# State-space powers of a vision tower: real and imaginary part in one tile, one operand of each VectorE operation in PSUM

## The diff under test

Real and imaginary part share one tile (q, u, w), so that a doubling takes four operations: a product of both parts with the real part of q, one with the imaginary part, and two sums. ScalarE copies each q into PSUM, and the first product is written to PSUM (`by_re`), the second to SBUF (`by_im`); so each of the four operations has one operand in PSUM. The first three doublings are done for all 128 heads at once, the others by quarters, the last in two halves of a quarter. GpSimd's steps are joined in the same manner and stay in SBUF. The products of the stage use two PSUM banks in turn in place of eight, the class token shares one more, and its operations stand at other places between the doublings. The table sets of ScalarE are loaded by hand: one set for exponential and logarithm, one for silu, one for gelu.

```diff
+        bank_pair = [ctx.enter_context(nc.psum_tensor(f"bank{i}", [P, 1024], F32)) for i in range(4)]
+        bank = [bank_pair[i // 2][:, (i % 2) * 512:(i % 2 + 1) * 512] for i in range(8)]
...
+            q = [sa(f"q{i}", [P, 2, HP]) for i in range(7)]
+            q_apart = [bank[k // 2][:, k % 2 * 2 * HP:(k % 2 + 1) * 2 * HP].rearrange("p (r h) -> p r h", r=2) for k in range(6)]
+            u_t = sa("u_t", [P, 1024])
+            by_re, by_im = bank_pair[2], u_t
+            K_BANKS, CLS_A, CLS_B = (bank[3], bank[6]), bank[7][:, 0:256], bank[7][:, 256:512]
... (ScalarE)
+                table_set(SET_EXP_LN)
+                nc.scalar.activation(bq[:, 0, :], b_re, ACT.Copy, scale=2.0)
+                nc.scalar.activation(bq[:, 1, :], b_im, ACT.Copy, scale=-2.0)
+                nc.scalar.activation(bq[:, 2, :], b_re, ACT.Copy, scale=-2.0).then_inc(bq_ready, 1)
+                for k in range(6):
+                    act.wait_ge(pow_done, k + 1)
+                    ins = nc.scalar.activation(q_apart[k], q[k][:, :, :], ACT.Copy)
+                ins.then_inc(q_copied, 1)
... (VectorE)
+                def grow(k, at, heads):
+                    m, hs = 1 << k, slice(at, at + heads)
+                    qr = q_apart[k][:, 0, hs].unsqueeze(1).unsqueeze(3).broadcast_to([P, 2, heads, m])
+                    qi = q_apart[k][:, 1, hs].unsqueeze(1).unsqueeze(3).broadcast_to([P, 2, heads, m])
+                    t0 = by_re[:, 0:2 * heads * m].rearrange("p (r h m) -> p r h m", r=2, h=heads)
+                    t1 = by_im[:, 0:2 * heads * m].rearrange("p (r h m) -> p r h m", r=2, h=heads)
+                    v.tensor_tensor(t0, u[:, :, hs, 0:m], qr, ALU.mult)
+                    step(v.tensor_tensor(t1, u[:, :, hs, 0:m], qi, ALU.mult))
+                    v.tensor_tensor(u[:, 0, hs, m:2 * m], t0[:, 0], t1[:, 1], ALU.subtract)
+                    return v.tensor_tensor(u[:, 1, hs, m:2 * m], t0[:, 1], t1[:, 0], ALU.add)
+                dve.wait_ge(q_copied, 1)
+                for k in range(3):
+                    step(grow(k, 0, HP))
                 for hq in range(4):
-                    for k in range(6):
-                        v.tensor_tensor(t0, u_re[:, hs, 0:m], qr, ALU.mult)
-                        step(v.tensor_tensor(t1, u_im[:, hs, 0:m], qi, ALU.mult))
-                        step(v.tensor_tensor(u_re[:, hs, m:2 * m], t0, t1, ALU.subtract))
-                        v.tensor_tensor(t0, u_re[:, hs, 0:m], qi, ALU.mult)
-                        step(v.tensor_tensor(t1, u_im[:, hs, 0:m], qr, ALU.mult))
-                        ins = v.tensor_tensor(u_im[:, hs, m:2 * m], t0, t1, ALU.add)
+                    at = hq * HQ
+                    for i, (k, first, heads) in enumerate(((3, at, HQ), (4, at, HQ), (5, at, HQ // 2), (5, at + HQ // 2, HQ // 2))):
+                        ins = grow(k, first, heads)
... (GpSimd, for b in 1 to 3)
-                        step(g.tensor_tensor(t0, wr, pr, ALU.mult))
-                        step(g.tensor_tensor(t1, wn, pi, ALU.mult))
-                        step(g.tensor_tensor(w_re[:, hs, b, :], t0, t1, ALU.add))
-                        step(g.tensor_tensor(t0, wn, pr, ALU.mult))
-                        step(g.tensor_tensor(t1, wr, pi, ALU.mult))
-                        ins = g.tensor_tensor(w_ni[:, hs, b, :], t0, t1, ALU.subtract)
+                        g.tensor_tensor(t0[:, :, :, :], w[:, :, hs, b - 1, :], pr, ALU.mult)
+                        step(g.tensor_tensor(t1[:, :, :, :], w[:, :, hs, b - 1, :], pi, ALU.mult))
+                        g.tensor_tensor(w[:, 0, hs, b, :], t0[:, 0, :, :], t1[:, 1, :, :], ALU.add)
+                        ins = g.tensor_tensor(w[:, 1, hs, b, :], t0[:, 1, :, :], t1[:, 0, :, :], ALU.subtract)
... (TensorE)
-                    if hb == 3:
-                        pe.wait_ge(cls_done, upto("logit_sb"))
+                        wait(pe, k_evac, 2 * hb + half - 1)
-                                o = bank[half * 4 + hb][32 * q:32 * q + 32, s * NA:(s + 1) * NA]
+                                o = K_BANKS[half][32 * q:32 * q + 32, s * NA:(s + 1) * NA]
+                transpose_xt()
+                logit()
... (ScalarE, each group of the mamba stage)
+                    if n == turn["silu"][0]:
+                        table_set(SET_SILU)
...
+                    if n == turn["silu"][1]:
+                        table_set(SET_EXP_LN)
```

More of the change, by code:

```diff
@@ L60, in sems, with table_set @@
             return [sem(n) for n in names.split()]
-        bank = [ctx.enter_context(nc.psum_tensor(f"bank{i}", [P, 512], F32)) for i in range(8)]
+        SET_EXP_LN, SET_SILU, SET_GELU = "natural_log_exp_and_others", "silu_and_others", "gelu_and_others"
+        def table_set(which):
+            nc.scalar.preload_act_table_set(which)
+        bank_pair = [ctx.enter_context(nc.psum_tensor(f"bank{i}", [P, 1024], F32)) for i in range(4)]
+        bank = [bank_pair[i // 2][:, (i % 2) * 512:(i % 2 + 1) * 512] for i in range(8)]
         k_scr = nc.dram_tensor("k_scr", (8, P, 512), F32).ap()
@@ L103, in vit_tower_kernel @@
             tmp = [sa(f"tmp{i}", [P, HP]) for i in range(8)]
-            q_re = [sa(f"q_re{i}", [P, HP]) for i in range(7)]
-            q_im = [sa(f"q_im{i}", [P, HP]) for i in range(7)]
+            HQ = HP // 4
+            q = [sa(f"q{i}", [P, 2, HP]) for i in range(7)]
+            q_re, q_im = [t[:, 0, :] for t in q], [t[:, 1, :] for t in q]
+            q_apart = [bank[k // 2][:, k % 2 * 2 * HP:(k % 2 + 1) * 2 * HP].rearrange("p (r h) -> p r h", r=2) for k in range(6)]
             q_t = [sa(f"q_t{i}", [P, HP]) for i in range(3)]
[L107 to L113, removed]
+            u = sa("u", [P, 2, HP, NA])
+            w = sa("w", [P, 2, HP, NB, NSEQ])
+            bq = sa("bq", [P, 3, HP])
+            u_t = sa("u_t", [P, 1024])
+            by_re, by_im = bank_pair[2], u_t
+            w_t = [sa(f"w_t{i}", [P, 2, HQ, NSEQ]) for i in range(2)]
+            K_BANKS, CLS_A, CLS_B = (bank[3], bank[6]), bank[7][:, 0:256], bank[7][:, 256:512]
             k_sb = sa("k_sb", [P, 8, 512])
@@ L144, in upto @@
                 return steps.index(name) + 1
-            ld_s4, ld_c, s4_exp, pow_step, u_step, w_step, pow64, u_done, w_done, k_bank, k_evac, k_store = sems(
-                "ld_s4 ld_c s4_exp pow_step u_step w_step pow64 u_done w_done k_bank k_evac k_store")
+            ld_s4, ld_c, s4_exp, bq_ready, pow_done, q_copied, pow_step, u_step, w_step, pow64, u_done, w_done, k_bank, k_evac, k_store = sems(
+                "ld_s4 ld_c s4_exp bq_ready pow_done q_copied pow_step u_step w_step pow64 u_done w_done k_bank k_evac k_store")
             BANKS = [half * 4 + hq for hq in range(4) for half in range(2)]
@@ L190, in evacuate @@
                     act.wait_ge(k_bank, i + 1)
-                    nc.scalar.activation(k_sb[:, i, :], bank[BANKS[i]][:, :], ACT.Copy).then_inc(k_evac, 1)
+                    nc.scalar.activation(k_sb[:, i, :], K_BANKS[i % 2], ACT.Copy).then_inc(k_evac, 1)
                 a = nc.scalar.activation
+                table_set(SET_SILU)
                 act.wait_ge(cls_done, upto("xnt"))
-                a(xnt[:, :, :], bank[3][:, 0:L].rearrange("p (j t) -> p j t", j=KL), ACT.Copy).then_inc(cls_done, 1)
+                a(xnt[:, :, :], CLS_A[:, 0:L].rearrange("p (j t) -> p j t", j=KL), ACT.Copy).then_inc(cls_done, 1)
                 act.wait_ge(cls_done, upto("inproj"))
-                a(xin_cls[:, :], bank[7][:, 0:KD], ACT.Copy).then_inc(cls_done, 1)
+                a(xin_cls[:, :], CLS_B[:, 0:KD], ACT.Copy).then_inc(cls_done, 1)
                 act.wait_ge(cls_done, upto("xin"))
-                a(zs[:, :], bank[7][:, KD:2 * KD], ACT.Silu).then_inc(cls_done, 1)
+                a(zs[:, :], CLS_B[:, KD:2 * KD], ACT.Silu).then_inc(cls_done, 1)
                 act.wait_ge(cls_done, upto("conv"))
                 a(xc[:, :], cv[:, :], ACT.Silu).then_inc(cls_done, 1)
+                table_set(SET_EXP_LN)
+                evacuate(0)
+                evacuate(1)
                 act.wait_ge(cls_done, upto("v"))
@@ L207, in _ @@
                 a(lw[:, :], uu[:, :], ACT.Ln, bias=1.0).then_inc(cls_done, 1)
-                for i in range(6):
+                for i in range(2, 8):
                     evacuate(i)
                 act.wait_ge(cls_done, upto("xtt"))
-                a(xnt[:, :, :], bank[3][:, 0:L].rearrange("p (j t) -> p j t", j=KL), ACT.Copy).then_inc(cls_done, 1)
+                a(xnt[:, :, :], CLS_A[:, 0:L].rearrange("p (j t) -> p j t", j=KL), ACT.Copy).then_inc(cls_done, 1)
                 act.wait_ge(cls_done, upto("logit"))
-                a(logits[:, 16, :], bank[7][:, 0:NE], ACT.Copy).then_inc(cls_done, 1)
-                evacuate(6)
-                evacuate(7)
+                a(logits[:, 16, :], CLS_B[:, 0:NE], ACT.Copy).then_inc(cls_done, 1)
             @block.vector
@@ L241, in _ @@
                 step(v.reciprocal(rec, den))
```

(109 more changed lines are left out.)

## The computation

```python
dtA = (-exp(inv_A_real) + 1j * A_imag) * exp(log_dt)[:, None]      # 256 heads x 64 states
dA = (1 + dtA / 2) / (1 - dtA / 2)
V = exp(log(dA)[:, :, None] * arange(256))                          # powers 0..255 of dA
K = 2 * einsum('chn,hnl->chl', C * B[None], V).real                 # C is the input x, 8 x 256 x 64
h = concatenate([cls_tok, K], axis=1)
h = h + mamba(layernorm(h))                                         # silu, softplus, scan over time
h = h + experts(layernorm(h))                                       # top 2 of 8, gelu
```

## The kernel as it stood

| | us |
|---|---|
| median of 3 runs (lowest, highest) | 1133.35 (1131.73, 1133.49) |
| the profiled execution, its time | 1134.34 |
| its span | 1132.5 |

### Its profile

The page is one execution under the profiler, slowest core; times in us unless marked ns, Lnnn a source line. Parts: engine busy times, 40 slices in busy tenths (PEclk is TensorE's granted clock), DMA queues, the critical chain, the costliest instruction groups (busy, mean ns, idle before and its releaser), DMA issues. The chain is left out here.

```text
span 1132.5 us, 18970 instructions
## 1 busy us (share of the span) xinstructions
PE 780.5 (69%) x5998; PEld 703.1 (62%) x5998; DVE 884.4 (78%) x1549; ACT 514.0 (45%) x1124; POOL 686.3 (61%) x750
## 2 busy tenths in 40 slices
PE   0423343777878768878686687664238999999997
PEld 0413232656677556766575566653127999999997
DVE  7899821999999999999999999995584654565652
ACT  0100014685585657565766666541005433344431
POOL 4956513566585675866756757662335576776763
PEclk9995565989889889698998999987658999999999
DMA  3000010000000100100001000000212333424220
GB/s 130 6 14 20 20 57 1 29 1 1 23 25 1 47 4 11 38 1 26 23 3 47 1 10 29 1 19 1 93 41 95 101 98 118 131 80 125 95 61 27
DMA packets 36574, 46.85 MB, mean 41 GB/s; under 512 B 14118, under 2 KB 27324, under 8 KB 36226
## 3 DMA queue, kind: packets, MB, share of 16 engines
q1 hardware_dynamic: 29570, 33.07, 9.0%
q0 software_dynamic: 6912, 12.66, 3.7%
HBM read 33.57 MB, written 11.81 MB: 40 GB/s over the span
## 5 line engine op out<-in xcount | busy, mean ns | idle before, releaser
L906 DVE TENSOR_TENSOR_SCAN hs<-da,h,bank 128x256 f32<-128x256 f32 x512 | 339.2, 722 | 11.3 <-PE bank L1017 8.9
L1033 PE MATMUL bank<-ident,hs 128*128 128x128 f32 x1024 | 166.7, 311 | 124.2 <-DVE yt L921 109.9
L1033 PEld LDWEIGHTS bank<-ident,hs 128*128 128x128 f32 x1024 | 132.2, 160 | 156.7 <-DVE hs L906 120.6
L780 ACT ACTIVATE da<-dt,neg_a 128x256 f32<-128x256 f32 x512 | 214.8, 500 | 1.8 <-issue 1.6
L687 POOL TENSOR_SCALAR bx<-dtxt,bc 128x512 f32<-128x512 f32 x256 | 186.2, 746 | 13.5 <-ACT dtxt L861 10.4
L1017 PE MATMUL bank<-ident,bx 128*128 128x128 f32 x1024 | 158.8, 307 | 2.9 <-POOL bx L687 2.9
L1568 PE MATMUL bank<-w2s,hts 128*112 128x256 f32 x1152 | 140.1, 281 | 12.0 <-DVE hts L1422 10.6
L1568 PEld LDWEIGHTS bank<-w2s,hts 128*112 128x112 f32 x1152 | 135.6, 175 | 14.0 <-issue 14.0
L1017 PEld LDWEIGHTS bank<-ident,bx 128*128 128x128 f32 x1024 | 141.3, 163 | 3.9 <-POOL bx L687 3.1
L921 DVE SCALAR_TENSOR_TENSOR yt<-bank,bc,yt 128x512 f32<-128x512 f32 x176 | 123.5, 727 | 2.2 <-PE bank L1033 2.2
L1557 PE MATMUL bank<-xes,w1s 128*128 128x322 f32 (+1 forms) x768 | 117.9, 315 | 1.2 <-DVE xes L1401 1.2
(11 more groups left out here) (243 smaller groups left out, 1273.3 us busy)
## 6 DMA issues: line engine op xcount, KB each, us to landing
w<-in_c_fc SPq DMA_DIRECT2D x8, 1024.0 KB, 5.1
w<-in_c_proj SPq DMA_DIRECT2D x8, 1024.0 KB
k_scr<-k_sb SPq DMA_DIRECT2D x8, 256.0 KB, 2.8
k_in<-k_scr SPq DMA_DIRECT2D x64, 32.0 KB, 2.2
x_res<-xn SPq DMA_DIRECT2D x8, 256.0 KB, 2.3
k_res<-k_in SPq DMA_DIRECT2D x8, 256.0 KB, 2.3
out<-h SPq DMA_DIRECT2D x8, 256.0 KB, 2.4
xt_scr<-xt SPq DMA_DIRECT2D x8, 256.0 KB, 2.3
```

Of the source, the lines that this page charges most:

```text
L780: ins = a(da[:, n % 4, k, :], dt[:, s, k, :], ACT.Exp, scale=neg_a[:, k, n:n + 1])
L906: ins = v.tensor_tensor_scan(hs[:, n % 2, k, :], da[:, n % 4, k, :], bank[2 * (n % 2) + k // 2][:, (k % 2) * GT:(k % 2 + 1) * GT], h0[:, k ...
L1033: last = nc.tensor.transpose(bank[4 + c][:, k * P:(k + 1) * P], hs[:, n % 2, k, c * P:(c + 1) * P], ident[:, :])
```

## Expected

VectorE was taken to bound the first stage: from 18.2 us, 7.1 + 54.4 + 9.5 + 1 us put the last power near 90 us, gaining about 47 us; table loads add 2.5, about 50 in all: 1084 us, range 1076 to 1098.

## On the chip

The edit saved 3.7% of the run time.

| | before | after |
|---|---|---|
| median, us (4 runs each, same chip) | 1133.42 | 1091.38 |
| lowest to highest | 1131.73 to 1135.9 | 1091.15 to 1092.51 |
| ratio | | 0.9629 (95% interval 0.961 to 0.9649) |
| span of the profiled execution | 1132.5 | 1090.7 |
| last power written | 137.4 | 95.9 |

A forecast was written before the change was run, and what follows sets the result against it.

The forecast's parts named there:

- the two engines would run side by side: First stage: VectorE and GpSimd no longer stretch each other after the change, and PSUM operands cost VectorE almost nothing.
- 7.1 us for three doublings and 54.4 us for four quarters: VectorE's powers, first stage: 12 operations for all heads, then 14 us or a little less per quarter of the heads.
- The way in which the time could have grown: VectorE's powers: broadcast operand or PSUM result halves its rate, 62 us become about 123; 1145 us; slower by over 0.2%: 0.03.
- The last power, forecast at 90 us: End of VectorE's powers in the first stage: about 90 us in place of 137.4, a gain of about 47 us.
- the term for the class token's work: VectorE in the first stage: class-token work adds about 9.5 us and one wait of about 1 us.
- in place of 50: Whole kernel: total gain of about 50 us, about 47 from the first stage and 2.5 from table loads.
- GpSimd done near 82 us, not last: GpSimd's first-stage work: 16 steps of 3.9 us, about 62 us from 9.4 us, plus about 11 us of waits and roots.
- two output banks suffice in place of eight: First-stage product outputs: two banks are enough, since a copy out takes 0.6 us and a bank's products over 3 us.
- 2.5 us from the table loads of the first projection: ScalarE in the first projection's chain: two table loads of 1.28 us go, saving 2.5 us.
- ScalarE's gain inside the groups would be hidden: Inside the groups VectorE is the limit, so ScalarE's gain from fewer table loads does not show.

## Afterwards

### Why the prediction was right, and which terms were mis-sized

**The main cause.** Before the change VectorE made the powers and GpSimd the weights at the same time, both from SBUF, and each held the other up. With q (the repeated squares, by which the powers are multiplied) and the first product of each doubling in PSUM, each of VectorE's four operations of a doubling reads one input from PSUM, and both engines run side by side: a 1024-element product takes 1.22 us beside a busy GpSimd. The changed kernel with q and the first product put back into SBUF, and nothing else altered, took 1122.15 us and wrote its last power at 124.0 us in place of 95.9: 28.2 of the 41.5 us that the last power gained. With GpSimd's work on the weights left out as well, the kernel with everything in SBUF wrote it at 89.0 us and the changed one at 88.8 us, so PSUM is not faster by itself.

The other 13.3 us come from VectorE's own path. With GpSimd's work left out of both forms it is shorter by 17.6 us (last power at 106.6 us in the old form, 89.0 us in the new one in SBUF). The powers take 12.0 us less of it, 60.5 us for 72.5, in 76 wider operations in place of 144: the three doublings that all heads share take 7.6 us once and a quarter then 13.2 us, where a quarter took 18.1 us. The waits for the class token's chain are 1.5 us in place of 7.4, since its operations stand at other places; one table load of 1.28 us is part of that, for with the compiler's loads in the changed kernel the wait was 2.77 us. Beside GpSimd, in SBUF, 4.3 us of the 17.6 are lost again to more disturbance. This split of the 13.3 us is worked out from the traces and not shown by a run for each part.

The Trainium skill, page "SBUF — State Buffer", section "Who interferes with whom", says that a VectorE instruction with two SBUF inputs contends with a GpSimd instruction that reads SBUF, and that one with at most one SBUF input, outside the two-port modes, does not. The trace agrees: beside GpSimd the sums, with one input in PSUM, took 0.69 us, and 1.02 to 1.11 us with both in SBUF. With q alone put back into SBUF, the first product read twice from SBUF and still wrote to PSUM: it took 1.53 us against 1.22, so an output in PSUM does not help.

**That the two engines would run side by side: right.** It was read from the mamba stage, where GpSimd's 512-element add kept 1.28 us beside a VectorE busy without a break. The powers were priced from unstretched rows at 7.1 us for three doublings and 54.4 us for four quarters, 61.5 us in all. They took 60.3 us: 7.6 us for the three doublings (the 256-element products took 0.60 us instead of 0.42 and the 128-element sums 0.38) and 13.2 us a quarter instead of 13.6, since an operation begins about 0.1 us before the one ahead of it ends. The way in which the time could have grown, a VectorE at half its rate on broadcast or PSUM operands, did not come about: the products took 1.22 us from PSUM and from SBUF alike.

**The last power, forecast at 90 us, came at 95.9 us: the term for the class token's work was mis-sized.** The forecast counted 9.5 us for these operations and 1 us for one wait; they took 15.6 us and the wait 1.5 us. For they stayed in SBUF, and GpSimd still holds them up: four operations of 16 elements took 0.81 us each in the changed kernel and 0.23 us with GpSimd's work left out, where the group took 7.9 us in all. With that work left out the last power came at 88.8 us; so the disturbance that is left costs 7.1 us. In the kernel before, the same operations took 13.1 us beside GpSimd, so its own rows would have shown more than half of the 6.1 us that were missing. This is the main reason why 42 us came in place of 50; the table loads below are the other.

**GpSimd done near 82 us, not last.** It was done at 88.0 us and still not last. Its 16 steps were cheaper than forecast, 3.6 us for 3.9, but its waits and the class token's roots took about 20 us where 11 were counted; the longest wait, 9.5 us, was for the class token's statistics, which the late VectorE gave.

**That two output banks suffice in place of eight: right.** TensorE began the last quarter's products within 0.1 us of the last power.

**2.5 us from the table loads of the first projection: they did not show in the time.** The size was about right, but TensorE's pace hid it. The input projection comes in units of 8 matrix products. Between runs in which its units took the same times (3.78, 1.99, 1.99 and 1.99 us), the stretch from the first statistics to the first scan took 42.35 us with the compiler's loads and 39.5 us with the loads by hand, 2.8 us less. In the changed kernel three units took 3.78 us each, where before the first took 3.37 us and the next 1.99 us each. So its stretch took 41.8 us, and 42.0 us before. What slowed TensorE there stays open. Its granted clock was 0.50 through these three units, that is 1.2 GHz of its two levels 1.2 and 2.4 GHz, and had been so since about 80 us; but with everything in SBUF three units took 3.78 us too, at a granted clock of 1.00. No run held the pace fixed. The changed kernel with the compiler's loads took 1092.6 us, no different within about 5 us.

The Trainium skill, page "ScalarE: Activation LUTs", section "Table sets: the hidden batching unit", says that one set holds both the exponential and the logarithm, so that one load serves both. The trace agrees: 37 loads of 1.28 us became 20.

**That ScalarE's gain inside the groups would be hidden: right.** From the first scan's exponential to the end it was 936.3 us before and 936.2 us after, with 17 loads fewer in the whole kernel, and 936.4 us in the changed kernel with the compiler's loads.

### What to carry to other kernels

Where VectorE and GpSimd work beside each other, compare the duration of one operation beside a busy and an idle neighbour. If it differs, give each long VectorE operation with two inputs one of them from PSUM; a copy of a small broadcast operand by ScalarE (0.39 us each here) is enough, and products written to PSUM serve the sums that follow. The output's place does not matter. Price what stays in SBUF by its stretched rows, short operations above all, and before counting a gain on a chain with matrix products, look at how long these products take in both traces: the granted clock alone did not tell it here.

### What the runs showed of the hardware that was not expected

- A short operation pays more than a long one: beside GpSimd a VectorE operation of 4 elements took 0.99 us instead of 0.16, and a 1024-element product with everything in SBUF 1.65 us instead of 1.22.
- GpSimd is held up as much: its 512-element products took 1.39 to 1.53 us beside a VectorE with everything in SBUF, and 1.07 to 1.09 us beside the changed one.
- With an idle GpSimd, 1024-element products took 1.22 us from SBUF and from PSUM alike; a broadcast operand in PSUM had no price.
- The first projection's units took 3.78 us at a granted clock of 0.50 in the changed kernel and at 1.00 with everything in SBUF. The first unit took 3.37 to 3.78 us in every run, and the later ones 3.78 or 1.99 us; where they took 1.99 us, the granted clock was 1.00.
